# Moving transposes out of a Newton loop, mean corrections ahead of the last covariance, and the far sample's place from GpSimd to ScalarE

### What does this kernel compute?

```python
    x = x + _L0_conv_ref(_gn(x), L0_conv_w_off, L0_conv_gamma, L0_conv_beta, L0_conv_w_pw)
    x = x + _L1_conv_ref(_gn(x), L1_conv_w1, L1_conv_b1, L1_conv_w2, L1_conv_b2)
    return x
...
    def _L0_conv_ref(x, w_off, gamma, beta, w_pw):
        xp = jnp.pad(x, ((0, 0), (0, 0), (1, 1), (1, 1)))
        offsets = jax.lax.conv_general_dilated(xp, w_off, window_strides=(1, 1), padding=((1, 1), (1, 1)), dimension_numbers=('NCHW', 'OIHW', 'NCHW'))
        off = offsets.reshape(b * c, hp * wp, 2)
        coords = off + grid[None]
        sampled = _bilinear_sample(xp.reshape(b * c, hp, wp), coords)
        xd = sampled.reshape(b, c, hp, wp)[:, :, 1:-1, 1:-1]
        mean = jnp.mean(xd, axis=(0, 2, 3), keepdims=True)
        var = jnp.var(xd, axis=(0, 2, 3), keepdims=True)
        xn = (xd - mean) * jax.lax.rsqrt(var + EPS)
        xn = xn * gamma[None, :, None, None] + beta[None, :, None, None]
        xr = jax.nn.relu(xn)
        return jnp.einsum('bchw,oc->bohw', xr, w_pw)
...
    def _L1_conv_ref(x, w1, b1, w2, b2):
        cov = covpool(xf)
        cov_sqrt = sqrtm_ns(cov, ITER_N)
        v = cov_sqrt.mean(axis=1)
        hdn = jax.nn.relu(jnp.einsum('oc,bc->bo', w1, v) + b1)
        a = jax.nn.sigmoid(jnp.einsum('oc,bc->bo', w2, hdn) + b2)
        return a[:, :, None, None] * x
...
        for i in range(iter_n):
            T = 0.5 * (3.0 * I - Z @ Y)
            Y_new = Y @ T
            if i < iter_n - 1:
                Z = T @ Z
            Y = Y_new
```

### What does the change do?

POOL gathers the offset first and the map second, and the row and column of the far sample, apart from the offset itself, are computed by five small ACT instructions. The count that decides on the far loop is made on ACT instead of DVE, and DVE reads it before it zeroes the last two images; the constants that DVE made there are made later. ACT centres the last pair of x after the tents. PE takes the sums of x1 before the last group of transposed results, and removes the means from the covariance before its last quarter. Transposes 3 and 5 come before the Newton loop, 6 and 7 behind it, and three single 128 by 128 matmuls (`stay_busy(1, 2)`), whose results are unused, are added on PE between the group norm's steps. Declarations, and parts that only the far loop uses, are left out of the diff.

```diff
@@ -335,7 +340,10 @@
         def rows3(ap):
             return ap.rearrange("p d (r k) -> p d r k", k=W)
-        chans, place, in_seven, at_seven, at_first, code = (found[:, j:j + 1] for j in range(6))
+        chans, place, in_seven, image_row, offset_row, code = (found[:, j:j + 1] for j in range(6))
+        in_half, first_row, at_W, row_bias, column_bias = (slp[:, 0:1], slp[:, 1:2], slp[:, 2:3], place_const[:, 0:1],
+                                                           place_const[:, 1:2])
+        magic, minus_magic, minus_two = (place_const[:, j:j + 1] for j in range(2, 5))
         def x_unit(u, first, cols):
...
@@ -423,6 +431,12 @@
                 pool.dma_start(gb[half, 1:2], beta.rearrange("(c k) -> c k", k=1)).then_inc(small_in, 16)
                 pool.dma_start(b2s[half, :], b2.rearrange("(c k) -> c k", k=1)).then_inc(small_in, 16)
             pool.dma_start(b1s[:], b1.rearrange("(c k) -> c k", k=1)).then_inc(small_in, 16)
+            nc.gpsimd.tensor_scalar(row_bias, rowcol0[:, 0:1], 1.0, -0.5 - 0.5 / W, ALU.mult,
+                                    ALU.add).then_inc(place_const_ok, 1)
+            nc.gpsimd.tensor_scalar(column_bias, rowcol0[:, 0:1], float(W), None, ALU.mult).then_inc(place_const_ok, 1)
+            nc.gpsimd.memset(magic, MAGIC).then_inc(place_const_ok, 1)
+            nc.gpsimd.memset(minus_magic, -MAGIC).then_inc(place_const_ok, 1)
+            nc.gpsimd.memset(minus_two, -2.0).then_inc(place_const_ok, 1)
             def gather_map():
                 nc.gpsimd.indirect_dma_start(slm[:].rearrange("p r k -> p (r k)"), None, gmap_d,
...
@@ -432,27 +446,20 @@
                 nc.gpsimd.indirect_dma_start(slo[:], None, off_d, bass.IndirectOffsetOnAxis(gidx[:, 0:1], 0)
                                              ).then_inc(slot_off_in, 16)
+            pool.wait_ge(off_saved, 16 * B)
+            pool.wait_ge(rows_ok, 1)
+            gather_offset()
             pool.wait_ge(gmap_saved, 16 * B)
-            pool.wait_ge(rows_ok, 1)
+            pool.wait_ge(rows_ok, 2)
             gather_map()
-            pool.wait_ge(off_saved, 16 * B)
-            pool.wait_ge(rows_ok, 2)
-            gather_offset()
             g = nc.gpsimd
-            ch, at, q, row = (slp[:, j:j + 1] for j in range(4))
-            steps.then(g.tensor_scalar(ch, in_seven, chans, -float(Q) / C, ALU.max, ALU.mult))
-            steps.link(g.tensor_scalar(at, at_seven, at_first, None, ALU.max))
-            steps.link(g.tensor_scalar(q, ch, at, None, ALU.add))
-            steps.link(g.tensor_scalar(row, q, 1.0 / W, 0.5 / W - 0.5, ALU.mult, ALU.add))
-            steps.link(g.tensor_scalar(slrc[:, 0:1], row, MAGIC, MAGIC, ALU.add, ALU.subtract))
-            steps.link(g.tensor_scalar(slrc[:, 1:2], slrc[:, 0:1], -float(W), q, ALU.mult, ALU.add))
-            steps.link(g.tensor_tensor(slrc[:], slrc[:], rowcol0[:], ALU.add))
+            pool.wait_ge(place_ok, 1)
             pool.wait_ge(slot_off_in, 16)
             steps.link(g.tensor_tensor(slrc[:], slrc[:], slo[:], ALU.add))
             g.tensor_scalar(slrc[:], slrc[:], 0.0, float(H + 1), ALU.max, ALU.min).then_inc(slot_rc_ok, 1)
             pool.wait_ge(most_ok, 1)
             more = nc.gpsimd.value_load(most[0:1, :].bitcast(i32))
-            with nc.gpsimd.If(more > TWO_BITS):
+            with nc.gpsimd.If(more > HALF_BITS):
                 pool.wait_ge(count_ok, 1)
                 nc.gpsimd.partition_all_reduce(rounds_max[:], count[:], P, MAX).then_inc(rounds_max_ok, 1)
                 pool.wait_ge(rounds_ok, 1)
...
@@ -567,14 +574,25 @@
             nc.scalar.activation(xr[:, 0], places, ACT.Sign, accum_out=counts[:, 1:2])
             nc.scalar.activation(xr[:, 1], mask[:, B - 1], ACT.Sign, accum_out=counts[:, 2:3]).then_inc(counts_ok, 1)
+            act.wait_ge(place_const_ok, 5)
+            slot_steps = Steps(act, place_steps)
+            slot_steps.then(nc.scalar.activation(in_half, place, ACT.Identity, bias=row_bias, scale=1.0 / W))
+            slot_steps.link(nc.scalar.activation(at_W, place, ACT.Identity, bias=column_bias))
+            slot_steps.link(nc.scalar.activation(first_row, in_half, ACT.Identity, bias=magic))
+            slot_steps.link(nc.scalar.activation(slrc[:, 0:1], first_row, ACT.Identity, bias=minus_magic))
+            nc.scalar.activation(slrc[:, 1:2], slrc[:, 0:1], ACT.Identity, bias=at_W,
+                                 scale=-float(W)).then_inc(place_ok, 1)
+            act.wait_ge(counts_ps, 1)
+            nc.scalar.activation(mostrow[:], ps[0:1, 7, 0:P], ACT.Relu, bias=minus_two[0:1],
+                                 accum_out=most[:]).then_inc(most_ok, 1)
+
             def sum_of_squares(g, b0, b1):
                 act.wait_ge(zeroed, g + 1)
                 nc.scalar.activation(x1[:, b0:b1], xd[:, b0:b1], ACT.Square,
                                      accum_out=sums[:, g, 1:2]).then_inc(sums_ok, 1)
             sum_of_squares(0, 0, STATS)
-            for t in range(2, T):
-                center_x(t)
+            center_x(2)
             act.wait_ge(positions_ok, 1)
             act.wait_ge(slot_rc_ok, 1)
             for k in range(2):
...
@@ -582,6 +600,7 @@
             last.then_inc(act_steps, 1)
             act.wait_ge(act_steps, 2)
             nc.scalar.activation(stent[:], stent[:], ACT.Relu, bias=1.0, scale=-1.0).then_inc(tents_ok, 1)
+            center_x(3)
             sum_of_squares(1, STATS, B)
             act.wait_ge(bn_v, 1)
...
@@ -600,9 +619,11 @@
                 act.wait_ge(nat_ps, j + 1)
                 nc.scalar.copy(x1[:, j], ps[:, NAT_BANK[j % 3], 0:Q]).then_inc(nat_ok, 1)
+            for j in range(2):
+                copy_natural(j)
             act.wait_ge(gn2_vps, 1)
             nc.scalar.activation(sd3[:], pstat[:, 48:48 + T], ACT.Sqrt, bias=eps[:], scale=0.5).then_inc(gn2_sd, 1)
-            for j in range(5):
+            for j in range(2, 4):
                 copy_natural(j)
             act.wait_ge(rtr_ok, 1)
             nc.scalar.activation(snorm[:], tr[:], ACT.Sqrt, scale=1.0 / PIX).then_inc(sn_ok, 1)
...
@@ -616,8 +637,10 @@
                         if k == 0:
                             act.wait_ge(u_ok, g + 1)
                         nc.scalar.copy(S[:, t0:t1], b_level(g)[:, :, 1:1 + C]).then_inc(s_ok, 1)
-                if k < 3:
-                    copy_natural(5 + k)
+                if k in (1, 2):
+                    copy_natural(3 + k)
+            for j in range(6, B):
+                copy_natural(j)
             act.wait_ge(hid_ps, 1)
             nc.scalar.activation(hd[:], pstat[0:HID, 256:256 + B].rearrange("p (a n) -> p a n", a=2), ACT.Relu,
                                  bias=b1s[:]).then_inc(hid_ok, 1)
...
@@ -753,14 +776,15 @@
                     for hh in range(2):
                         for par in range(2):
                             m = xt[:, 3 * t + k, hh, C * par:C * par + C]
-                            mm(pcov[C * par:C * par + C, t], m, m, start=(t == 0 and k == 0 and hh == 0), stop=False)
+                            last = mm(pcov[C * par:C * par + C, t], m, m, start=(t == 0 and k == 0 and hh == 0),
+                                      stop=(t == T - 1 and k == 2 and hh == 1))
+                return last
             def remove_means(t):
                 pe.wait_ge(apart_ok, 1)
                 for par in range(2):
-                    last = mm(pcov[C * par:C * par + C, t], sapart[:, 2 * t + par], srn[:], start=False, stop=(t == T - 1))
-                return last
+                    mm(pcov[C * par:C * par + C, t], sapart[:, 2 * t + par], srn[:], start=False, stop=False)
             def natural(j):
...
@@ -778,29 +802,32 @@
             finish_group(3)
             covariance(1)
             finish_group(4)
-            finish_group(5)
-            covariance(2)
             pe.wait_ge(wst_ok, 1)
             pe.wait_ge(rs_ok, T)
             mm(pstat[0:B, 64:64 + C], rsum[:], wst[:], start=True, stop=True)
             for par in range(2):
                 last = mm(pstat[C * par:C * par + C, 52:52 + T], wst[:], rsum[:, par:B:2], start=True, stop=True)
             last.then_inc(sums_ps, 1)
-            covariance(3)
+            finish_group(5)
+            covariance(2)
             pe.wait_ge(mc_ok, 1)
             mm(pstat[:, 56:56 + T], pairm[:], mc[:], start=True, stop=True).then_inc(gm_ps, 1)
             for t in range(T):
-                last = remove_means(t)
-            last.then_inc(cov_ps, 1)
+                remove_means(t)
+            covariance(3).then_inc(cov_ps, 1)
             natural(0)
             natural(1)
+            stay_busy(1, 2)
             pe.wait_ge(gn2_q, 1)
             mm(pstat[:, 48:48 + T], pairm[:], q3[:], start=True, stop=True).then_inc(gn2_vps, 1)
             natural(2)
+            natural(3)
+            stay_busy(1, 2)
             pe.wait_ge(rhs3_ok, 1)
             mm(ps[:, 3, 0:T * C + T], blockones[:], rhs3[:], start=True, stop=True).then_inc(row_ps, 1)
```

(50 more changed lines are left out.)

### What does the profiler show before the change?

One profiled execution on the slowest core, in us unless ns is written; L12 is line 12 of the kernel. 1 busy time (PEld: TensorE's weight loads), 2 busy tenths in 40 slices (PEclk: granted clock), 3 DMA queues, 4 the chain that ended last, 5 costly groups with the idle time before them and its releaser, 6 DMA issues.

```text
span 105.8 us, 2280 instructions
## 1 busy us (share of the span) xinstructions
PE 85.9 (81%) x851; PEld 59.9 (57%) x851; DVE 76.8 (73%) x247; ACT 61.0 (58%) x123; POOL 19.3 (18%) x43
## 2 busy tenths in 40 slices
PE   6979999999999999999119885699986899996200
PEld 5766554555555454457018784598874678885100
DVE  6669688599999999999999939994555643233320
ACT  2254595989998987697976431682204283440440
POOL 7947980000000000000028840000000000000000
PEclk9999999999999999999995899999995555555555
DMA  3684717998796857802001300000000000000065
GB/s 64 175 319 113 186 27 160 252 207 240 189 194 185 205 139 158 293 0 111 0 3 33 119 6 0 0 0 0 6 0 3 0 0 6 0 0 0 0 253 193
DMA packets 5482, 10.16 MB, mean 96 GB/s; under 512 B 1216, under 2 KB 2272, under 8 KB 5472
## 3 DMA queue, kind: packets, MB, share of 16 engines
q1 hardware_dynamic: 4784, 9.29, 32.0%
q0 software_dynamic: 528, 0.45, 1.6%
q10 hardware_dynamic: 160, 0.30, 0.9%
HBM read 1.92 MB, written 5.14 MB: 67 GB/s over the span
## 4 chain that ended last, share of the span: by engine, by line
DVE 37%; PE 33%; issue 8%; ACT 7%; POOL 6%; DMA 3%; ACTq 1%; POOLq 0%; DVEq 0%
PE ps L679 9%; PE ps L811 7%; DVE rows_at_x L949 6%; PE ps L722 6%; DVE rows_at_x L964 4%; DMA x_pairs<-in_x_dram 3%; PE ps L771 3%; DVE rows_at_x L958 3%; DVE row_difference L944 3%; DVE rows_at_x L970 2%; PE ps L756 2%; DVE largest_abs_offset L938 2%; POOL slot_map L428 2%; DVE neighbour_row L960 2%; DVE rows_at_x L973 2%
## 5 line engine op out<-in xcount | busy, mean ns | idle before, releaser
L679 PE MATMUL ps<-gmap,w_off_taps 128*64 128x288 f32 (+1 forms) x384 | 38.3, 414 | 1.1 <-DVE w_off_taps L918 1.1
L679 PEld LDWEIGHTS ps<-gmap,w_off_taps 128*64 128x64 f32 (+1 forms) x384 | 20.1, 134 | 18.5 <-issue 6.1
L492 ACT COPY rows_at_x<-x_differences 128x864 f32<-128x864 f32 x8 | 7.4, 922 | 3.8 <-DVE x_differences L926 2.1
L428 POOL DMA_INDIRECT slot_map<-gmap_scratch,gather_rows x1 | 2.4, 2352 | 39.3 <-DVE gather_rows L997 39.3
L949 DVE COPY_PREDICATED rows_at_x<-positive_offsets,x_differences 128x864 f32<-128x864 int32 x8 | 9.1, 1143 | 0.2 <-ACT positive_offsets L503 0.2
L713 PE MATMUL ps<-ident,x_pairs 128*96 128x128 f32 x48 | 7.1, 314 | 0.9 <-DVE ar_images_and_places_max L1058 0.9
L713 PEld LDWEIGHTS ps<-ident,x_pairs 128*96 128x96 f32 x48 | 6.6, 195 | 1.6 <-DVE ar_images_and_places_max L1058 1.1
L485 ACT ACTIVATE gmap<-x_pairs,gn_shift,gn_rstd 64x576 f32<-64x576 f32 x8 | 7.0, 880 | 0.5 <-DVE gn_shift L908 0.4
L503 ACT ACTIVATE positive_offsets<-ps 128x576 f32<-128x576 f32 x8 | 5.2, 651 | 3.4 <-PE ps L679 3.3
L722 PE MATMUL ps<-w_pw_blocks,relu_out 128*96 128x128 f32 x48 | 6.0, 278 | 0.9 <-ACT relu_out L592 0.9
L517 ACT ACTIVATE abs_offsets<-offsets 128x576 f32<-128x576 f32 x8 | 6.5, 815 | 0.3
(11 more groups left out here) (195 smaller groups left out, 161.3 us busy)
## 6 DMA issues: line engine op xcount, KB each, us to landing
offset_scratch<-offsets SPq DMA_DIRECT2D x8, 288.0 KB, 3.3
hmap<-gmap SPq DMA_DIRECT2D x16, 98.0 KB, 2.5
gmap_scratch<-gmap SPq DMA_DIRECT2D x8, 196.0 KB, 3.2
gmap<-gmap SPq DMA_DIRECT2D x7, 189.0 KB, 2.9
x_pairs<-in_x_dram SPq DMA_DIRECT2D x4, 288.0 KB, 3.2
out_dram<-result SPq DMA_DIRECT2D x4, 288.0 KB, 2.6
w_off_natural<-in_L_conv_w_off_dram ACTq DMA_DIRECT2D x2, 144.0 KB, 3.7
w_natural<-in_L_conv_w_dram POOLq DMA_DIRECT2D x4, 2.0 KB, 2.4
```

Of the source, the lines that this page charges most:

```text
L492: nc.scalar.copy(rows3(hrow[:, par]), windows(dx[:, par, 0:HH, 0:W], 3, MC - 1)).then_inc(left_ok, 1)
L679: return mm(ps[out, 2 * par + chunk, 0:Q], wt[rows, slot, out], conv_window(gmap[rows, b], at, NP), start=start, stop=stop)
```

### How fast was the old version?

| | before |
|---|---|
| device time, median of 3 runs | 107.88 us (107.17 to 107.96) |
| time of the profiled execution | 107.69 us |
| span of the profiled execution | 105.8 us |
| PE busy | 85.9 us (81%) |
| DVE busy | 76.8 us (73%) |
| ACT busy | 61.0 us (58%) |
| POOL busy | 19.3 us (18%) |

### Faster or slower?

Change in run time: -4.3%.

The kernel took 101.99 us after the change (median of 10 runs, 101.34 to 102.85) against 107.79 us before (10 runs, 106.11 to 108.00), which is 5.8 us less by the medians. The ratio is 0.9572, with a 95% interval of 0.9502 to 0.9642; it leaves out, as slow, seven of the ten runs before, those of 107.71 us and more, and against the other three (106.11 to 107.17 us) the gain is some 4.5 us. The profiled execution after took 103.15 us, longer than all of these, and TensorE's mean granted clock was lower in it than in most (0.909, where most had about 0.94); its stages are read with that in mind.

A forecast was written before the change was run, and what follows sets the result against it. Bound by the chain of waits: far sample's weights 1.5 us, Newton loop 1.3 us, corrections 0.3 us, sum 3.1 us, or 104.8 us; a held clock, four chances in ten, near 101.5 us. Predicted 104.0 us, range 101.0 to 106.0 us.

The forecast's parts named there:

- its open term: TensorE's granted clock, 1.00 before 79 us and 0.50 in the Newton loop; holding it full: about 3 us more, four chances in ten.
- front part: Wait for the far sample's weights: offset gathered first, place worked out on ScalarE; at most 2.26 us, 1.5 us kept.
- The corrections ahead of the last covariance: Corrections made before the last covariance on TensorE save some 0.3 us, since the same matmuls remain.
- The three transposes: Newton loop: three transposes of about 0.67 us between the iterations' products leave the chain, 2.0 us.
- Given back: Two transposes now behind the Newton loop partly fall into waits; 0.7 us off the 2.0 us leaves 1.3 us.
- the clock's cause: Added matmuls fill waits between 79 us and the loop and may hold the full clock; four chances in ten.
- The sum without the clock: Far sample's weights, Newton loop and corrections together: 3.1 us gained, or 104.8 us as the prediction wrote it.
- the likeliest case: The clock is not held full by the added matmuls: 3.1 us gained, 104.8 us.
- a held clock: Added matmuls keep the full clock into the Newton loop: about 3 us more, near 101.5 us, four chances in ten.
- The copies' latency: Newton loop at full clock: products shrink from 2.15 us towards an estimated 1.4 us or so, worth about 3 us.
- The strongest way to end slower: Low clock, group norm's matmuls delayed, late map gather: 3.1 us lost, 1.2 us added, 109.1 us; slower by over 1%: 0.04.

### Why was the prediction right, and where it was off?

The range, 101.0 to 106.0 us, holds the measured 101.99 us, and the waits and transposes that the prediction named as the gain are gone. The clock, its open term, was off in its cause and in its size.

The main cause of the gain (5.8 us by the medians) is that the transposes left the Newton loop. Without the filler matmuls (the added ones with unused results), the kernel took 102.83 us with transposes 5, 6 and 7 outside the loop and 106.02 us with them put back in it: 3.2 us, and the two ranges do not overlap (102.38 to 103.71 and 105.40 to 106.23 us). With the fillers the same step is from 101.99 to 106.12 us by the medians, 4.1 us; but one of these four runs, with a mean clock of 0.929 instead of 0.860 to 0.880, took 103.52 us, 1.5 us above 101.99 us. So by that one run the transposes cost something at a higher clock too, and more goes with the clock.

The loop's length, from the first product to the vector products, shows both parts. In the profiled executions it was 11.3 us with the transposes put back and the clock at 0.50; 8.5 us in the kernel after, where the clock was 0.50 until 89.5 us and 1.00 from there; and 7.5 us at a clock of 1.00 throughout, in the kernel in which the front part alone was put back, though TensorE waited there in the first iteration for VectorE. Of the 2.8 us between the first two, 2.0 us are the three transposes of 0.67 us on the chain, 0.4 us are given back by a transpose that now stands at the loop's end, and the rest, 1.2 us by subtraction, goes with the clock. In the kernel before it was 11.6 us: ScalarE's load of a function table (85.00 to 86.28 us) stood there on the chain in the first iteration, and after the change, with two of ScalarE's copies moved ahead, it no longer does.

In most executions after the change the clock was higher than in the profiled one (about 0.94 against 0.909, spans of 98.9 to 99.7 us against 101.0 us). From the complete covariance to the vector products it was 14.4 us in the profiled one and 12.2 us at the clock of 1.00 throughout, with the same loop and fillers. That difference of 2.2 us is close to the 1.9 us between the profiled span and the commonest, 99.1 us, so in most executions the clock was probably high for most of that stretch; no trace of one was kept, so this is not shown.

That the clock goes with the transposes' place is shown by the runs: with them in the loop, 11 of 12 executions of three kernels (with fillers, without, and with the transposes as ordinary matmuls) had a mean clock of 0.853 to 0.885, and one had 0.929, with 103.52 us; with them outside, all 12 of the kernel after had 0.902 to 0.953, the ten with the earlier stages put back 0.891 to 0.960, and the four without the filler matmuls 0.881 to 0.908. So the fillers bear on the clock too, by less; with the transposes inside no such effect shows. What in the loop keeps the clock down is not settled. TensorE is shown busy all through a loop that stayed at 0.50 (7.00 of 7.00 us), so it isn't idle time on TensorE that the profile would show. With the transposes inside and no fillers, the clock came back at 92.9 us in the profiled execution, 0.7 us behind the last transposes. As ordinary matmuls instead of in TensorE's transpose mode, they left the clock at 0.50 as well, and the kernel took 108.30 us; but each group of them then took 1.52 us instead of 0.67 us, so the mode alone is not the cause, and that it has no part is not shown. The Trainium skill, "TensorE: Matmul & The Clock Gate", Part 4: PE-mode transpose, says that the full clock doesn't engage for transposes in that mode, as they don't count as busy time in the same way. Here the exchange of the mode alone did not bring the clock back.

Point by point:

- The front part was put at 1.5 us, with VectorE's stretch before the far sample's weights (61.12 to 63.38 us) as the bound and the reading of the count as what is lost. VectorE did not stand for all of these 2.26 us: it worked on the count and on constants up to 61.81 us and was idle for 1.57 us; the change moved the work away too. The wait is gone, the reading costs 0.63 us, and the stretch from locating the far sample to the moments became 1.5 us shorter. In device time the front part alone put back made 0.9 us, with overlapping intervals. The mechanism holds, and the size on that stretch.
- The corrections ahead of the last covariance were put at 0.3 us. From the first transposed group to the complete covariance it is 10.95 us before and 10.78 us after: 0.17 us. They need VectorE's new order: in a kernel with the front part and VectorE's old order put back, TensorE stood 1.53 us for the fourth sum of relu's output, and it took 104.64 us; with the front part alone put back it took 102.87 us.
- The three transposes were put at 2.0 us, and that was right, to the 0.67 us each. Given back were to be 0.7 us. The traces show 0.40 us for the transpose at the loop's end, and 0.42 us of the lead lost ahead of the loop: 1.33 us at the complete covariance are 0.91 us at the first product, where transposes and a filler stand before it on TensorE.
- The step that failed is the clock's cause. It was given four chances in ten and hung on the fillers holding the full clock up to and through the loop; nothing was put on the transposes' leaving the loop. In the profiled execution the fillers did not hold it (it fell at 79.2 us, at 79.5 us before), with the front part alone put back, and the same fillers, it stayed at 1.00 from 58.3 to 95.8 us. But without any filler the kernel still took 102.83 us. The sum without the clock, 3.1 us, gives 104.7 us from the 107.79 us: 1.9 us of the 2.7 us by which it lay too high came without the fillers, and 0.8 us, within overlapping ranges, with them. So the clock's gain belonged for the most part in the likeliest case, and that 101.99 us lies so near the 101.5 us named for a held clock is in part luck.
- The clock's size was off too. The copies' latency was estimated to bound an iteration at 1.4 us, against 2.15 us, worth about 3 us; no run shows 1.4 us. At the clock of 1.00 an iteration took 1.7 us, so four of them gain 1.8 us. A held clock also shortens the way to the loop, which had no term: from the complete covariance to the first product it is 4.7 us at 1.00 and 5.85 us in the profiled execution after.

The strongest way to end slower, a low clock and delays ahead of the loop with a late map, did not arise: VectorE's product with the gathered map (L1126) started at 63.09 us, right behind the moments, and the delays ahead of the loop were the 0.42 us.

### What carries over to other kernels?

When the engine on the chain runs in a loop at a lowered clock, work between its steps costs its own time and may keep the clock down as well, so what the loop's result doesn't need is best put ahead of it or behind it; count the clock as a term of its own, with a time at either level, and read it from several runs, since a single profile can show either. An engine that takes a result earlier gains only if the engine that makes it also makes it earlier, so look at both lists. To tell what a part of a change is worth, put back that part alone, and look in the trace for a wait that wasn't there before.

### What did the runs show of the hardware?

The granted clock was 0.50 over 7.00 us of a loop in which TensorE is shown busy without a gap (transposes put back), and 1.00 over 7.00 us of one in which it was busy for 6.09 us (transposes outside): a full row of busy time is no sign of a full clock.

Of two gathers on POOL the first took over twice as long as the second, whichever it was: before, the map first, 2.35 us, and the offset second, 1.03 us; after, the offset first, 2.07 us, and the map second, 1.02 us (timeline of POOL after):

```profile
55.54 2.07 POOL L446 DMA_INDIRECT slot_offset<-offset_scratch,gather_rows  x1 [38.81 <-DVE gather_rows L1026]
57.91 1.02 POOL L442 DMA_INDIRECT slot_map<-gmap_scratch,gather_rows  x1 [0.30 <-issue]
```

So putting the small gather first did not keep its short time; it was done early because the map's no longer stood before it.

At the clock of 0.50, three float32 transposes of 96 by 128 took 0.67 us in the transpose mode and 1.52 us as ordinary matmuls by the identity, in which the profile counts twice as many instructions (6 instead of 3).
